# Gated delta rule mixer with MoE: decays for two chunks at once, delta spreads moved ahead

## The edit

The decays of chunks c and c + 1 are made together in every second loop step, on tiles twice as wide. For this the projection lies one loop step further behind the layer norm (the later stages too), so the loop has 73 steps, not 72, and the product for z is made for two chunks in one step. ScalarE's exponential for the decays runs once for two chunks. In VectorE's order the first spread now follows the third decay step, not the eighth and the keys; then come keys and queries, then the second spread, and the other decay steps behind it. The rows of the solve are divided anew over the places and the two steps.

```diff
-LAG_PROJ, LAG_GRAM, LAG_REC, LAG_OUT, LAG_ROUTE, LAG_SCORE = 1, 2, 5, 6, 7, 8
+LAG_PROJ, LAG_GRAM, LAG_REC, LAG_OUT, LAG_ROUTE, LAG_SCORE = 2, 3, 6, 7, 8, 9
...
-            ROWS = (((10, 13), (1, 1)), ((13, C - 1), (1, 6)), ((C, C), (6, 10)))
-            EARLY_DECAY = 8
-            MID_DECAY = 10
+            ROWS = (((8, 11), (1, 2)), ((11, C - 1), (2, 6)), ((C, C), (6, 8)))
+            EARLY_DECAY = 3
...
-                        if act_on(c):
-                            wait(act, "decay_steps", c, DECAY, 3)
-                            act.activation(u32[:], w32[:], ACT.Exp, bias=zero[:]).then_inc(M["expz_done"], 1)
+                        if act_on(c) and c % 2 == 0:
+                            wait(act, "decay_steps", c // 2, DECAY, 3)
+                            act.activation(u2[:], wz[:], ACT.Exp, bias=zero[:]).then_inc(M["expz_done"], 1)
...
-                            ins = v.tensor_scalar(den[:, 0:H], u32[:, 0:H], 2.0, None, ALU.add)
+                            ins = v.tensor_scalar(den[:, 0:2 * H], u2[:, 0:2 * H], 2.0, None, ALU.add)
...
-                        first = k % 2 == 1
+                        first = k % 2 == 0
+                        decaying = act_on(c) and c % 2 == 0
...
-                        if act_on(c):
-                            wait(v, "z_done", c)
...
+                        if decaying:
+                            wait(v, "z_done", c // 2)
...
                         rows_and_decays(0, 2, 0, EARLY_DECAY)
+                        spread_delta(0)
                         if act_on(c):
 
                             wait(v, "inv_done", c)
...
-                        spread_delta(0)
-                        rows_and_decays(1, 0, EARLY_DECAY, MID_DECAY, rest=False)
                         spread_delta(1)
-                        rows_and_decays(1, MID_DECAY - EARLY_DECAY, MID_DECAY, DECAY - 3)
+                        rows_and_decays(1, 0, EARLY_DECAY, DECAY - 3)
...
-                            for kc in range(KC):
-                                ins = pe.matmul(small_z, hT8[:, c % 8, kc, :], w_ab[:, kc, :],
-                                                start=(kc == 0), stop=(kc == KC - 1))
-                            ins.then_inc(M["z_done"], 1)
+                            if c % 2 == 0:
+                                wait(pe, "hT_done", c + 1)
+                                for j in range(2):
+                                    for kc in range(KC):
+                                        ins = pe.matmul(small_z[:, j, :], hT8[:, (c + j) % 8, kc, :], w_ab[:, kc, :],
+                                                        start=(kc == 0), stop=(kc == KC - 1))
+                                ins.then_inc(M["z_done"], 1)
```

More of the change, by code:

```diff
@@ L133, in program @@
             sig = mb("sig", [P, 3, E])
[L134 to L139, removed]
+            z2 = mb("z2", [P, 4 * H])
+            wz = mb("wz", [P, 4 * H])
+            u2 = mb("u2", [P, 4 * H])
+            den = mb("den", [P, 4 * H])
+            rec = mb("rec", [P, 4 * H])
+            ser = mb("ser", [P, 6, 2 * H])
             decay_rep = mb("decay_rep", [P, 2, H, C])
@@ L245, in state_diag @@
                                          op=ALU.mult)
-            small_z, small_rl, small_st = zbank[:, 0:2 * H], obank[:, 1, 2 * H:2 * H + NE], obank[0:NE, 1, P:2 * P]
+            small_z, small_rl, small_st = zbank[:, 0:4 * H].rearrange("p (c n) -> p c n", c=2), obank[:, 1, 2 * H:2 * H + NE], obank[0:NE, 1, P:2 * P]
             def slot(k, lag, size=4):
@@ L277, in _ @@
                     sp.dma_start(w_out[:], wout.rearrange("(g p) n -> p g n", p=P)).then_inc(K["c_in"], 16)
-                    sp.dma_start(z32[:, 0:H], a_log.partition_broadcast(P)).then_inc(K["c_in"], 16)
+                    sp.dma_start(z2[:, 0:H], a_log.partition_broadcast(P)).then_inc(K["c_in"], 16)
                     sp.dma_start(dtb[:, 0:H], dt_bias.partition_broadcast(P)).then_inc(K["c_in"], 16)
@@ L444, in _ @@
                     link(act.activation(x4[0:B, 0, :], h[0:B, :], ACT.Exp, scale=-1.0, bias=zero[0:B, :]))
-                    link(act.activation(neg_rate[:], z32[:, 0:H], ACT.Exp, bias=zero[:]))
+                    link(act.activation(neg_rate[:], z2[:, 0:H], ACT.Exp, bias=zero[:]))
                     act.wait_ge(K["c_pe"], 3)
@@ L549, in step @@
                         if act_on(c):
-                            wait(act, "decay_steps", c, DECAY, DECAY)
+                            wait(act, "decay_steps", c // 2, DECAY, DECAY)
                             wait(act, "ab_done", c - 1)
-                            act.activation(decay_rep[:, 0], bcast(ser[:, 5, :].unsqueeze(2), [P, H, C]), ACT.Exp,
+                            act.activation(decay_rep[:, 0], bcast(ser[:, 5, (c % 2) * H:(c % 2 + 1) * H].unsqueeze(2), [P, H, C]), ACT.Exp,
                                            bias=zero[:]).then_inc(M["alpha_done"], 1)
-                            act.activation(decay_rep[:, 1], bcast(rec[:, H:].unsqueeze(2), [P, H, C]), ACT.Copy) \
+                            act.activation(decay_rep[:, 1], bcast(rec[:, (2 + c % 2) * H:(3 + c % 2) * H].unsqueeze(2), [P, H, C]), ACT.Copy) \
                                 .then_inc(M["beta_done"], 1)
@@ L696, in decay_step @@
                         if j == 0:
-                            ins = v.tensor_scalar(den[:, 0:H], u32[:, 0:H], 2.0, None, ALU.add)
+                            ins = v.tensor_scalar(den[:, 0:2 * H], u2[:, 0:2 * H], 2.0, None, ALU.add)
                         elif j == 1:
-                            ins = v.tensor_scalar(den[:, H:], u32[:, H:], 1.0, None, ALU.add)
+                            ins = v.tensor_scalar(den[:, 2 * H:], u2[:, 2 * H:], 1.0, None, ALU.add)
                         elif j == 2:
@@ L702, in decay_step @@
                         elif j == 3:
-                            ins = v.tensor_tensor(out=ser[:, 0, :], in0=u32[:, 0:H], in1=rec[:, 0:H], op=ALU.mult)
+                            ins = v.tensor_tensor(out=ser[:, 0, :], in0=u2[:, 0:2 * H], in1=rec[:, 0:2 * H], op=ALU.mult)
                         elif j == 4:
@@ L715, in decay_step @@
                         elif j == last + 2:
-                            ins = v.tensor_scalar(ser[:, 2, :], z32[:, 0:H], 0.0, None, ALU.max)
+                            ins = v.tensor_scalar(ser[:, 2, :], z2[:, 0:2 * H], 0.0, None, ALU.max)
                         elif j == last + 3:
@@ L720, in decay_step @@
                         else:
-                            ins = v.tensor_tensor(out=ser[:, 5, :], in0=ser[:, 3, :], in1=neg_rate[:], op=ALU.mult)
+                            ins = v.tensor_tensor(out=ser[:, 5, :].rearrange("p (c h) -> p c h", c=2),
+                                                  in0=ser[:, 3, :].rearrange("p (c h) -> p c h", c=2),
+                                                  in1=bcast(neg_rate[:].unsqueeze(1), [P, 2, H]), op=ALU.mult)
                         ins.then_inc(M["decay_steps"], 1)
@@ L744, in rows, with rows_and_decays @@
                                     solve_row(even, row + part // 2, part % 2 == 1)
-                        def rows_and_decays(place, part0, j0, j1, rest=True):
+                        def rows_and_decays(place, part0, j0, j1):
                             for j in range(j0, j1):
-                                if act_on(c):
+                                if decaying:
                                     decay_step(base, j)
                                 rows(place, part0 + j - j0, part0 + j - j0 + 1)
-                            if rest:
-                                rows(place, part0 + j1 - j0, 2 * C)
+                            rows(place, part0 + j1 - j0, 2 * C)
                         def spread_delta(h_):
@@ L762, in spread_delta @@
                                                 op=ALU.mult).then_inc(M["ddiag_done"], 1)
-                        base = c * DECAY if act_on(c) else None
+                        base = c // 2 * DECAY
                         if act_on(r):
@@ L799, in step @@
                         rows(0, 0, 2)
-                        if act_on(c):
-                            wait(v, "z_done", c)
-                            wait(v, "expz_done", c - 1)
-                            v.tensor_tensor(out=z32[:], in0=small_z, in1=dtb[:], op=ALU.add) \
+                        if decaying:
+                            wait(v, "z_done", c // 2)
+                            wait(v, "expz_done", c // 2 - 1)
+                            v.tensor_tensor(out=z2[:].rearrange("p (a c h) -> p a c h", a=2, c=2),
+                                            in0=small_z.rearrange("p c (a h) -> p a c h", a=2),
+                                            in1=bcast(dtb[:].rearrange("p (a h) -> p a h", a=2).unsqueeze(2), [P, 2, 2, H]),
+                                            op=ALU.add).then_inc(M["decay_steps"], 1)
+                            v.wait_ge(M["decay_steps"], base + 1)
```

(10 more changed lines are left out.)

## What the kernel has to compute

```python
q = l2norm(q) / sqrt(D);  k = l2norm(k)
dt    = softplus(x @ Walpha + dt_bias)
alpha = exp(-exp(A_log) * dt)
beta  = sigmoid(x @ Wbeta)
def step(state, inp):                       # once a token
    q_t, k_t, v_t, a_t, b_t = inp
    state  = a_t[..., None, None] * state
    stored = einsum('bhij,bhj->bhi', state, k_t)
    delta  = b_t[..., None] * (v_t - stored)
    state  = state + einsum('bhi,bhj->bhij', delta, k_t)
    return state, einsum('bhij,bhj->bhi', state, q_t)
```

## Baseline

| what | value |
| --- | --- |
| time, median of 3 (range) | 2503.33 us (2503.28 to 2506.37) |
| the profiled execution, its own time | 2512.66 us |
| its span | 2510.9 us |
| granted TensorE clock, mean of the span | 0.965 |
| PE / DVE / ACT / POOL busy, whole span | 2270.2 / 1882.2 / 1288.5 / 999.8 us |
| PE / DVE / ACT busy share, 700 to 800 us (mixer) | 94% / 92% / 56% |
| state additions L1033, 2048 matmuls | 248.4 us busy, 75.9 us idle before them, ended by DVE d_diag L760 |
| residual sum L404 on POOL (128x256), one | 900 ns

### Its profile

How to read it: one execution, slowest core, us unless ns; L and a number is a source line. 1 busy time by engine, 2 the same in 40 slices (tenths; PEclk the granted TensorE clock), 3 DMA queues, 4 the chain that set the end, 5 groups by cost and what they waited for, 6 DMA issues and landing times. The chain is left out here.

```text
span 2510.9 us, 52953 instructions
## 1 busy us (share of the span) xinstructions
PE 2270.2 (90%) x18501; PEld 2183.4 (87%) x18501; DVE 1882.2 (75%) x4934; ACT 1288.5 (51%) x3437; POOL 999.8 (40%) x1072
## 2 busy tenths in 40 slices
PE   3699999999999999999999999728999999999998
PEld 2599889898898898899898998718999999999997
DVE  2589989899999999999999998568645554554543
ACT  2445555555555555555555554225445555554543
POOL 2233343443443443443443433134444444444443
PEclk7799999999999999999999999858999999999999
DMA  1112222222222222222122221132223332333222
GB/s 58 26 37 44 41 52 46 41 52 45 42 52 41 45 51 44 44 52 44 42 52 43 44 47 40 29 108 70 39 42 77 83 75 45 77 54 65 45 43 28
DMA packets 346696, 125.57 MB, mean 50 GB/s; under 512 B 280944, under 2 KB 339776, under 8 KB 346304
## 3 DMA queue, kind: packets, MB, share of 16 engines
q1 hardware_dynamic: 321344, 88.48, 15.9%
q0 software_dynamic: 25088, 33.70, 8.3%
HBM read 54.69 MB, written 33.88 MB: 35 GB/s over the span
## 5 line engine op out<-in xcount | busy, mean ns | idle before, releaser
L1729 POOL DMA_INDIRECT out_dram<-ys,row_col x128 | 213.5, 1668 | 396.9 <-DVE ys L1429 377.4
L1033 PE MATMUL rec_banks<-ap,d_diag 128*128 128x96 f32 x2048 | 248.4, 281 | 75.9 <-DVE d_diag L760 75.9
L1033 PEld LDWEIGHTS rec_banks<-ap,d_diag 128*128 128x128 f32 x2048 | 240.0, 196 | 88.2 <-issue 88.1
L1597 PE MATMUL bank<-w_hi,act_hi 128*128 128x256 f32 x1024 | 288.3, 282 | 0.0
L1599 PE MATMUL bank<-w_hi,act_lo 128*128 128x256 f32 x1024 | 288.2, 281 | 0.0
L1598 PE MATMUL bank<-w_lo,act_hi 128*128 128x256 f32 x1024 | 288.2, 281 | 0.0
L1401 DVE TENSOR_TENSOR act_lo<-act_full,act_hi 128x512 fp32r<-128x512 f32 x256 | 174.0, 690 | 114.5 <-ACT act_hi L1529 112.5
L1073 PE MATMUL gram<-mk,k_diag 128*128 128x96 f32 (+2 forms) x2048 | 250.6, 283 | 1.2 <-DMA k_diag<-k_pair 1.2
L1073 PEld LDWEIGHTS gram<-mk,k_diag 128*128 128x128 f32 x2048 | 245.1, 200 | 3.1 <-DMA k_diag<-k_pair 3.1
L964 PE MATMUL rec_banks<-mk,s_diag 128*128 128x96 f32 x2048 | 246.5, 273 | 1.3 <-DVE s_diag L242 1.3
L964 PEld LDWEIGHTS rec_banks<-mk,s_diag 128*128 128x128 f32 x2048 | 239.0, 192 | 1.9 <-DVE s_diag L242 1.9
(11 more groups left out here) (286 smaller groups left out, 6686.9 us busy)
## 6 DMA issues: line engine op xcount, KB each, us to landing
k_diag<-k_pair SPq DMA_DIRECT2D x256, 64.0 KB, 2.3
t_diag<-t_pair SPq DMA_DIRECT2D x128, 128.0 KB, 3.5
w_raw<-in_L_ffn_w_dram SPq DMA_DIRECT2D x16, 1024.0 KB
x<-in_L_attn_x_dram SPq DMA_DIRECT2D x64, 128.0 KB
xr<-in_L_attn_x_dram SPq DMA_DIRECT2D x64, 128.0 KB
out_dram<-x SPq DMA_DIRECT2D x64, 128.0 KB
h_rows<-h SPq DMA_DIRECT2D x64, 128.0 KB
tok<-h_rows,row_col POOLq DMA_INDIRECT x128, 2.8
```

The source lines that it names most:

```text
L1033: ins = pe.matmul(twice(h_, j), d_diag[:, u].rearrange("p g i -> p (g i)"), repeated(moving), start=False, stop=True, skip_group_check=True)
L1597: pe.matmul(out_, w_up.bitcast(F32R), x_up.bitcast(F32R), start=start, stop=False)
L1729: pool.indirect_dma_start(out_rows, bass.IndirectOffsetOnAxis(ap=row_col[:, t, pair:pair + 1], axis=0), ys[:, q % RING, i, :], None, compu ...
```

## Timing with the edit

The kernel now needs 2.6% less time.

| | before | after |
| --- | --- | --- |
| median (range) | 2504.85 us (2503.28 to 2506.99) | 2442.73 us (2441.59 to 2444.09) |
| ratio, 95% interval | | 0.9744 (0.9732 to 0.9757) |
| last state additions begin in the trace | 1624.40 us | 1556.83 us |
| PE / DVE busy, 300 to 1400 us | 1033.06 / 1011.78 us | 1077.51 / 1052.16 us |
| length of a loop step, mean of 48 | 23.74 us | 22.64 us |

The kernel became 62 us faster, inside the mixer. The profiled execution of before took 2512.66 us, 8 us above its median, and that of after 2443.46 us, so the two traces stand 69 us apart and not 62.

The account below looks back on a forecast made before the run. The prediction held TensorE's own work unchanged, so its stall before the state additions bounded the gain: 2503 - 76 (stall) + 5 (added loop step) + 18 (new waits on h) = 2450 us, range 2432 to 2485.

Parts of the forecast that it names:

- The stall and its position: Mixer, TensorE before the state additions: VectorE reaches the first spread about 2 us earlier, so the whole 75.9 us can go.
- The wait for h: Layer norm's chain over ScalarE and GpSimd to h, with the output's gating: 0.3 us a step, about 18 us, comes back.
- The added loop step: Mixer loop: one more step, holding little beside a layer norm, costs an estimated 5 us.
- buys nothing more; its wait for the states grows instead: VectorE in the mixer: decays cost about half, some 2.3 us a step less, with no further gain, only longer waiting.

## Looking back

### Why the prediction came out as it did

**The main cause of the 62 us.** The change takes away TensorE's wait for the first delta spread, which was 75.9 us of idle time and is 0.0, and at the same time relieves VectorE, which did not have the time to keep up with a faster TensorE. Both are needed: with VectorE's new order alone, decays still chunk by chunk, the kernel gained 15 us although the wait had gone (1.4 us left); with the decays of two chunks together but the old order it gained 16 us, with 48.0 us of the wait left; together 62 us. The 16 us are low for a second reason: behind its longer stalls TensorE ran 13 of 64 groups of additions at a lower clock, in 5.41 us each and not 3.78, 15 us more than in the kernel before; without that it would be about 31 us, an estimate, and the two halves still fall short of 62.

**The stall and its position: right, its size too small.** The prediction said that VectorE would reach the spread early enough in both kinds of step and that the whole stall could go. It went. It was put at 75.9 us, the idle time of the page. From the start of the matmuls before it (the turn of h2, the second layer norm's output) to the start of the additions, the mean over 48 steps fell from 1.68 to 0.22 us, 1.46 us a step, 93 us if all 64 steps were like these. The idle time in them was 1.30 us a step; the other 0.16 us is an overlap of matmuls that follow each other directly: the turn of 0.38 us is followed by the additions after 0.22 us. After a wait that overlap is lost too, and the profile does not count it as idle. For all 64 steps this gives 75.9 + 10 = 86 us, an estimate.

**The wait for h: right in kind, too small.** h is the first layer norm's output, modulated by GpSimd, which TensorE turns. It was expected that 0.3 us a step, 18 us, would come back as waits on the chain over ScalarE and GpSimd. The distance from the output product to the turn of h grew from 0.87 to 1.49 us, 0.62 us a step, 40 us. Stall and give-back were both put too low, and the errors nearly cancel (93 - 40 = 53 us, where 76 - 18 = 58 was forecast), which is luck. The two traces differ by 69 us, and the difference lies in two gains that the forecast did not have, 0.32 us a step or 20 us: TensorE waits less for the squares of the keys and queries (0.18), and no group of additions runs at the lower clock any more (0.14).

**The added loop step: wrong, and harmless.** It was put at 5 us. The kernel before with nothing but the longer lags, and so 73 steps, took 2507.06 us beside 2509.37.

**The step that failed: VectorE's saved work "buys nothing more; its wait for the states grows instead".** The forecast took TensorE as the only limit, and so took the removed stall for the whole gain. VectorE's wait for the state pairs from ScalarE did not grow, it vanished: 33.3 us from 300 to 1400 us before, no such wait worth a line after. VectorE was busy for 92% of that stretch before and for 96% after (1011.78 and 1052.16 of 1100 us), and waits in only 0.33 us of a step. And its load counts: with the order alone and four of the 18 decay instructions of a chunk left out, all of them behind both spreads, the gain rose from 15 to 35 us; with 12 small instructions put back into every second step of the changed kernel it fell from 62 to 39 us. The same sum for the order alone, a stall of 76 us less 18 for new waits, would have said 58 us, and the chip gave 15. With the order alone VectorE's waits fell from 1.26 to 0.5 us a step and its busy time rose from 21.84 to 22.44 us for the same work, so the step became only 0.25 us shorter. The time fell in the range since the change happens to contain both halves; as far as it goes by this step, that is luck too.

**Where VectorE's saved work went.** The decays cost 4.5 us a step before and 2.5 us after (the means of their instructions, added up); 2.3 us of saving had been forecast. Yet VectorE's busy time per step went only from 21.84 us (1011.78 / 1100 x 23.74) to 21.66 us. Of the 2.0 us saved, 1.3 went into instructions that got longer without doing more (the two scans 0.5 us a step, the rows of the solve 0.7); the rest is neighbours that overlap less (the instructions' times add up to 25.3 us a step before and 24.5 after, and 3.4 and 2.9 us of that lie over each other). The same groups, from 300 to 1400 us (behind the first bar: busy us, mean ns of one), in the kernel before:

```profile
L879 DVE TENSOR_TENSOR_SCAN gam<-alpha,start 128x256 f32<-128x256 f32 x46 | 41.8, 909 | 0.0
L710 DVE SCALAR_TENSOR_TENSOR ser<-ser 128x16 f32<-128x16 f32 x235 | 40.0, 170 | 3.2
L875 DVE TENSOR_TENSOR_SCAN dec<-alpha,ident_rep 128x256 f32<-128x256 f32 x46 | 31.4, 682 | 0.4 <-issue 0.4
```

and after:

```profile
L879 DVE TENSOR_TENSOR_SCAN gam<-alpha,start 128x256 f32<-128x256 f32 x49 | 56.5, 1154 | 0.0
L875 DVE TENSOR_TENSOR_SCAN dec<-alpha,ident_rep 128x256 f32<-128x256 f32 x49 | 45.5, 929 | 0.2
L709 DVE SCALAR_TENSOR_TENSOR ser<-ser 128x32 f32<-128x32 f32 x120 | 42.2, 352 | 0.0
```

Half as many series instructions, each on twice the columns, took 352 ns and not 170 ns in the mean, and the two scans, which the change does not touch, grew by 250 ns each. The timelines tell why, first for the series. GpSimd's, after:

```profile
824.62 0.80 POOL L389 TENSOR_TENSOR og<-o_r 128x256 f32<-128x256 f32 x1 [5.52 <-ACT o_r L512]
826.33 0.73 POOL L394 TENSOR_TENSOR h<-xn,mod 128x256 f32<-128x256 f32 x1 [0.91 <-ACT xn L530]
```

VectorE's in the same microseconds:

```profile
824.75 0.71 DVE L709 SCALAR_TENSOR_TENSOR ser<-ser 128x32 f32<-128x32 f32 x1
...
825.53 0.18 DVE L709 SCALAR_TENSOR_TENSOR ser<-ser 128x32 f32<-128x32 f32 x1
...
826.39 0.71 DVE L709 SCALAR_TENSOR_TENSOR ser<-ser 128x32 f32<-128x32 f32 x1
```

An instruction of 0.18 us takes 0.71 us when it starts just behind one of GpSimd, and ends when that one does. In the kernel before, this gating (og) began under the second spread in all 47 steps, whose 1.22 us did not change. With the spreads moved ahead it meets the series or the rows instead. The scans go the same way: one that starts while GpSimd works takes 0.96 to 1.21 us and one that does not 0.66 to 0.69. The gam scan started so in 23 of 46 steps before and in all 49 after, the dec scan in none before and in 25 of 49 after. VectorE's work moved; what GpSimd does beside it stayed. The Trainium skill, "SBUF — State Buffer", section "Who interferes with whom", says that VectorE and GpSimd share a pair of ports as an exclusive lock: a VectorE instruction with two inputs in SBUF contends with a GpSimd instruction that reads SBUF, the order of issue decides which of the two has to wait, and a VectorE instruction with at most one SBUF input, outside the two-port modes, does not contend. This trace agrees: 0.71 us for the series, 1.22 us unchanged for the spread, which reads PSUM and one SBUF tile.

**What stays open.** How the 47 us beyond the order alone divide was not settled. VectorE's load is part: leaving out four decay instructions behind the spreads gave 20 us. Two chunks together also take VectorE's wait for ScalarE's exponential (18.4 us from 300 to 1400 us with the order alone, 9.9 in the changed kernel) and most of the decays in front of the spread out of every second step; no run changed that alone. No run changed where GpSimd's instructions fall with everything else kept, so what the contention costs in time of the kernel is not measured. That the wait for h is not the limit by itself is shown only for the order alone, where h made earlier (ScalarE's layer norm and GpSimd's work on h moved ahead) brought 5 us more. In the changed kernel the same move cost 28 us: the wait for h went, and TensorE waited for the k diagonals instead, and in part for the spread.

### What to carry to other kernels

When the engine that stalls and the engine that it stalls for are both over 90% busy in a stage, take the stall away on paper and ask whether the second engine's work fits into the shorter step. Here TensorE stood 1.3 us a step waiting and VectorE 1.26 us; the reordering that ended the first took 0.76 us from the second, and only 0.25 of that became a shorter step, since VectorE's own instructions got longer in the new order. After that only less work helped (15 us for the order, 62 with less work). Where a wait ends also says little once two engines are this close: with h made early, nearly the same step length (0.11 us less) showed as waits for the k diagonals and the spread.

### What the hardware showed that was not expected

- A wait of TensorE costs more than its idle time: the matmul behind it also loses an overlap of about 0.16 us (a group of 0.38 us, and the next starts 0.22 us after it began when nothing is waited for).
- Behind a stall of 1.4 to 2.0 us TensorE ran some groups of additions at half its clock: 5.41 us and not 3.78, the granted clock 0.50 of full speed in the middle of two such groups. Where VectorE made the decays of two chunks together in the old order this was 13 of 64 groups, 21 us; in the kernel before 4, in the changed one none. Other groups behind equal stalls kept their 3.78 us, so the length of the stall alone does not decide it.
- Short VectorE instructions beside a GpSimd tensor operation take up to its whole length: 0.18 to 0.71 us for the series, 670 to 1,150 ns for a scan of 128x256. What is moved ahead on VectorE also changes which instruction meets GpSimd.
- Small VectorE instructions put between two row instructions of the solve, where the second needs the first, were free: the second started 0.29 us behind the first with one between them and 0.28 without.
- One more loop step, with little more than a layer norm in it, was free (2507.06 beside 2509.37 us).
